# Second attention of a two-layer block: the last head group run by query tile, and its first k projection run by token tile

**Trace summary.** The page is one execution under the profiler, slowest core; times in us unless marked ns, Lnnn a source line. Parts: engine busy times, 40 slices in busy tenths (PEclk is TensorE's granted clock), DMA queues, the critical chain, the costliest instruction groups (busy, mean ns, idle before and its releaser), DMA issues.

```text
span 548.8 us, 11202 instructions; the slowest of 8 cores (541.0 to 549.1 us)
## 1 busy us (share of the span) xinstructions
PE 444.9 (81%) x4604; PEld 223.0 (41%) x4604; DVE 410.3 (75%) x752; ACT 280.3 (51%) x359; POOL 127.4 (23%) x168
## 2 busy tenths in 40 slices
PE   3596678878678899999999999995648778589997
PEld 2252233333343444444444444454325444235553
DVE  6339788978798878898889973784698994357555
ACT  3243444654458766877668772443656556121110
POOL 3501222648320000000000000606099840000000
PEclk9999578978968899999999999999757778969999
DMA  8933100003101101110110202865122210000000
GB/s 219 287 93 89 30 2 2 3 2 43 44 1 41 40 3 39 41 40 6 38 39 3 59 1 66 257 221 177 46 97 79 90 67 3 0 0 1 2 19 19
DMA packets 29154, 31.69 MB, mean 58 GB/s; under 512 B 12848, under 2 KB 18608, under 8 KB 28848
## 3 DMA queue, kind: packets, MB, share of 16 engines
q1 hardware_dynamic: 28240, 30.40, 19.2%
q10 hardware_dynamic: 864, 0.59, 0.5%
HBM read 26.63 MB, written 0.52 MB: 49 GB/s over the span
## 4 chain that ended last, share of the span: by engine, by line
PE 46%; DVE 31%; issue 7%; SPq 5%; ACT 4%; DMA 4%; POOL 1%; ACTq 1%; DVEq 0%; POOLq 0%
PE turn L1520 11%; PE score L2016 7%; PE turn L892 6%; DVE nf_compared L1198 5%; DVE a_Mx L707 4%; PE score L1231 4%; PE turn L823 3%; PE score L876 3%; DVE nf_am L1104 2%; SPq L533 2%; PE score L862 2%; PE score L2035 2%; DMA select<-in_own_rows 2%; PE score L1236 2%; PE score L848 1%
## 5 line engine op out<-in xcount | busy, mean ns | idle before, releaser
L1208 ACT ACTIVATE nf_compared<-nf_vn,nf_offset 128x1536 f16<-128x1536 f32 x70 | 107.1, 1569 | 1.8 <-DVE ao L766 1.6
L680 ACT ACTIVATE a_PT<-score 128x1024 f32<-128x1024 f32 (+2 forms) x80 | 64.6, 811 | 76.4 <-PE score L876 48.7
L707 DVE TENSOR_REDUCE a_Mx<-score 128x2 f32<-128x256 f32 (+2 forms) x96 | 79.4, 859 | 18.3 <-PE score L848 17.9
L1231 PE MATMUL score<-nf_compared,nf_diag 64*64 64x512 f16 x800 | 73.6, 394 | 12.5 <-DVE nf_compared L1198 8.5
L1198 DVE TENSOR_SCALAR nf_compared<-nf_vn 128x1536 f16<-128x1536 f32 x80 | 75.9, 949 | 0.0
L876 PE MATMUL score<-a_Qst,a_Kst 50*128 50x128 f16 (+5 forms) x256 | 33.5, 306 | 37.7 <-DVE a_Mx L707 17.3
L1236 PE MATMUL score<-nf_compared,nf_diag 64*64 64x256 f16 x800 | 57.4, 274 | 0.0
L1788 POOL TENSOR_TENSOR nf_compared<-nf_compared,arena 128x256 f32<-128x256 f32 (+1 forms) x10 | 8.5, 875 | 192.0 <-DMA nf_compared<-in_w 192.0
L1231 PEld LDWEIGHTS score<-nf_compared,nf_diag 64*64 64x64 f16 x800 | 24.1, 108 | 49.3 <-issue 25.5
L862 PE MATMUL score<-a_Kst,a_Qst 48*128 48x128 f16 (+2 forms) x192 | 34.3, 364 | 11.0 <-DMA a_Qst<-a_qs 5.6
L592 POOL TENSOR_SCALAR_AFFINE_SELECT a_PT<-a_PT 128x256 f32<-128x256 f32 x64 | 30.9, 500 | 52.4 <-ACT a_PT L680 52.0
(11 more groups left out here) (245 smaller groups left out, 1037.8 us busy)
## 6 DMA issues: line engine op xcount, KB each, us to landing
nf_raw<-in_w SPq DMA_DIRECT2D x22, 256.0 KB, 4.0
dq_unit<-in_w SPq DMA_DIRECT2D x5, 1024.0 KB, 12.4
arena<-in_w SPq DMA_DIRECT2D x1, 2816.0 KB, 19.2
w_raw<-in_wqkv SPq DMA_DIRECT2D x4, 512.0 KB, 10.7
xres<-in_w SPq DMA_DIRECT2D x2, 1024.0 KB, 6.0
ao<-in_w SPq DMA_DIRECT2D x2, 1024.0 KB, 8.2
nf_vn<-in_wqkv SPq DMA_DIRECT2D x4, 384.0 KB, 5.1
nf_compared<-in_w SPq DMA_DIRECT2D x3, 512.0 KB, 6.6
```

Source lines behind the costliest of these rows:

```text
L680: act.activation(PT[hh][:, :, chunk_at[c]:chunk_at[c] + chunk_n[c]], score[pair_of["T", s, hh, c]][:, :, 0:chunk_n[c]], ACT.Exp, scale=sca ...
L707: dve.tensor_reduce(Mx[:, u, :, e, qt], score[pair_of["S", g, hh, t]][:, :, s_at[qt]:s_at[qt] + KEYS * (qt + 1)], AX.X, ALU.max).then_inc( ...
L1208: act.activation(signs[made % len(signs)], unit.vn[i % 2][:, :], ACT.Sign, scale=SIGN_LINES[n][0], bias=self.offset[:, n:n + 1]).then_inc( ...
L1231: prod = pe.matmul(bank[a][64 * j:64 * j + 64, :], self.diag[half, first + part, :], mask[half, j * D:(j + 1) * D], **ends)
```

**Timings so far.**

| what | value |
| --- | --- |
| time, median of three runs | 560.74 us (552.47 to 562.64) |
| profiled execution's own time | 551.8 us |
| span in the profile, slowest core (core 6) | 549.1 us, granted clock 0.901 |
| TensorE matmul busy | 444.9 us (81%) |
| VectorE busy | 410.3 us (75%) |
| ScalarE busy | 280.3 us (51%) |
| GpSimd busy | 127.4 us (23%) |
| chain that ended last | PE 46%, DVE 31%, issue 7%, SPq 5%, ACT 4%, DMA 4% |

**Reference program.**

```python
x = x + _L0_attn_ref(_layernorm(x), Wq, bq, Wk, bk, Wv, bv)     # 32 query heads, 16 key heads of 16, causal
x = x + _L0_ffn_ref(_layernorm(x), w1, w2, w3)                  # NF4 weights, silu(gate) * up, down
x = x + _L1_attn_ref(_layernorm(x), Wq, Wk, Wv, Wo)             # rope, 32 query heads, 8 key heads, causal, then Wo
x = x + _L1_ffn_ref(_layernorm(x), w1, w1_scale, w3, w3_scale, w2, w2_scale)  # block-scaled quantised activations
```

```python
q = _rope(q, THETA)
k = _rope(k, THETA)
scores = jnp.einsum('bkgqd,bkmd->bkgqm', qg, k) / np.sqrt(HEAD_DIM)
scores = jnp.where(causal, scores, -jnp.inf)
attn = jax.nn.softmax(scores, axis=-1)
out = jnp.einsum('bkgqm,bkmd->bkgqd', attn, v)
out = out.transpose(0, 2, 1, 3).reshape(b, s, HIDDEN)
return out @ Wo
```

**Patch.** The change touches both attentions and the edge to the second feed-forward. TensorE may start a projection of the first attention once the weight tile that it reads is split, and it may start the k projection of the second attention, now made in token tiles of 128, on the first three input tiles. Row maxima are placed by two DMAs a half set in place of four. In the second attention the q projections of sets 2 and 3 move behind S of set 0, with SyncE's copies for them behind the row copies of set 0. The last set leaves the loop: its T steps take two PSUM pairs in turn in the order of `ORDER`, its V products, transpose back, division and output projection are made query tile by query tile, and the sum, layer norm and quantisation of tile 0 (class `SecondFront`, the old `front` cut in three) stand in its lists. Some splits of the feed-forward weights move too. Blank lines are left out here.

```diff
-                N_ROWS = 16 * MROWS * 2
+                N_ROWS = 16 * MROWS
...
-                AT_QUERY = (NCH + 2, SUB - 2) if NCH == 3 else (2, 4)
+                AT_QUERY = {(-1, NCH + 2): 2, (-1, SUB - 2): 3} if NCH == 3 else {(-1, SUB - 1): 2, (0, 3): 3}
+                FIRST_SPLIT = AT_BACK if NCH == 3 else AT_BACK - 1
...
+                TILED = NCH == 2
+                ORDER = [(0, 0), (0, 1), (1, 0), (1, 1), (2, 0), (3, 0), (2, 1), (3, 1)]
...
+                if TILED:
+                    turns += [("T", LAST, *at) for at in ORDER]
                 pair_of = {step: 2 if step[:2] == ("T", LAST) else n % 3 for n, step in enumerate(turns)}
+                if TILED:
+                    for n, at in enumerate(ORDER):
+                        pair_of["T", LAST, *at] = 1 + n % 2
...
-                        for f in range(2):
-                            for k in range(MROWS):
-                                at = 64 * f + ROWS + k
-                                sp.dma_start(Qst[g ][at:at + 1, 2 * u:2 * u + 2, :].rearrange("k h (q n) -> k (h q) n", n=P),
-                                             msp[f * 2 * NQ:(f + 1) * 2 * NQ, u, k, :]).then_inc(s_rows[u], 16)
+                        for k in range(MROWS):
+                            sp.dma_start(Qst[g][ROWS + k:64 + ROWS + k + 1:64, 2 * u:2 * u + 2, :].rearrange("f h (q n) -> f (h q) n", n=P),
+                                         msp[:, u, k, :]).then_inc(s_rows[u], 16)
...
-                        if s < 0:
+                        if s < 0 and NCH == 3:
                             stack(sp, 2, 0)
                             stack(sp, 2, 1)
                         if s >= 0:
                             rows(s, 1)
+                        if s == 0 and NCH == 2:
+                            stack(sp, 2, 0)
+                            stack(sp, 2, 1)
                         if s + 1 < NG:
                             rows(s + 1, 0)
-                        if s < 0:
+                        if s == (0 if NCH == 2 else -1):
                             stack(sp, 3, 0)
                             stack(sp, 3, 1)
-                        side.sync(sp, s)
+                        if s == 0 and NCH == 2:
+                            side.sync(sp, -1)
+                        if s >= 0 or NCH == 3:
+                            side.sync(sp, s)
...
+                    if TILED:
+                        last_exp(0)
+                        last_exp(1)
+                        side.w.high(act, 10, 0)
+                        last_exp(2)
+                        out_t(LAST - 1, 1)
+                        last_exp(3)
+                        evacuate(0)
+                        side.w.high(act, 10, 1)
+                        evacuate(1)
+                        last_exp(4)
+                        last_exp(5)
+                        last_exp(6)
+                        evacuate(2)
+                        out_t(LAST, 0)
+                        last_exp(7)
+                        side.w.high(act, 11, 0)
+                        evacuate(3)
+                        side.w.high(act, 11, 1)
+                        out_t(LAST, 1)
+                        evacuate(4)
...
+                    if TILED:
+                        split_max(LAST, 1)
+                        norm(LAST - 1, 0)
+                        side.w.low(dve, 10, 0)
+                        norm(LAST - 1, 1)
+                        side.w.low(dve, 10, 1)
+                        norm_tile(0)
+                        side.front.sums(dve, 0)
+                        norm_tile(1)
+                        side.front.normalise(dve, 0)
...
                 @block.tensor
                 def _(pe):
-                    entered(pe)
+                    side.begin(pe)
...
+                    def project_k_by_tile():
+                        to = enter(("k", 0))
+                        for m in range(QT):
+                            if m == QT - 1:
+                                entered(pe)
+                            at = slice(m * P, (m + 1) * P)
+                            for k in range(DT):
+                                for i, (w, xx) in enumerate(((wh, xT_hi), (wh, xT_lo), (wl, xT_hi))):
+                                    last = pe.matmul(to[:, at], w[:, k, D:D + P], xx[:, k, at],
+                                                     start=(k == 0 and i == 0), stop=(k == DT - 1 and i == 2))
+                        last.then_inc(s_kp, 1)
...
+                    def weigh_tile(tile):
+                        to = enter(("av", LAST, tile))
+                        reach(pe, s_exp, LAST * SUB + (6, 8)[tile])
+                        kts = [kt for kt in range(QT) if QSTEP * kt < (tile + 1) * P]
+                        for w in range(2):
+                            for kt in kts:
+                                lo, hi = max(QSTEP * kt, tile * P), (tile + 1) * P
+                                for f in range(2):
+                                    for e in range(2):
+                                        at = 32 * (2 * f + e)
+                                        last = pe.matmul(to[at:at + 32, w * P + lo - tile * P:(w + 1) * P],
+                                                         V[:, LAST % NKG, kt, kv_of(LAST, f, 2 * w + e), :],
+                                                         PT[2 * w + e][:, f, pt_at[kt] + lo - QSTEP * kt:pt_at[kt] + hi - QSTEP * kt],
+                                                         start=(kt == 0), stop=(kt == kts[-1]))
+                                if w == 1 and kt == kts[-1]:
+                                    last.then_inc(s_av, 1)
+                                yield
...
-                        q = itertools.chain(project(2, 0), project(3, 0))
+                        q = itertools.chain(project(2, 0), project(3, 0) if NCH == 3 else ())
                         for n in range(SUB):
-                            do(q, 3 if NCH == 3 else 6)
+                            if NCH == 3 or n > AT_BACK:
...
+                        elif NCH == 2:
+                            late = project(3, 0)
+                            do(late, 6)
...
-                        do(project(0, 1))
+                        project_k_by_tile()
...
+                    entered(pe)
...
+                    if TILED:
+                        last_scores_t(0)
+                        max_t(LAST, 1)
+                        last_scores_t(1)
+                        back(LAST - 1, 0)
+                        late = weigh(LAST - 1, 1)
+                        do(late, 1)
+                        last_scores_t(2)
+                        do(late)
+                        last_scores_t(3)
+                        transpose(0)
+                        back(LAST - 1, 1)
+                        multiply(0, 0)
+                        transpose(1)
+                        last_scores_t(4)
+                        multiply(1, 0)
+                        last_scores_t(5)
+                        last_scores_t(6)
+                        transpose(2)
+                        do(weigh_tile(0))
+                        last_scores_t(7)
+                        back(LAST, 0)
+                        late = weigh_tile(1)
+                        do(late, 4)
+                        transpose(3)
+                        multiply(2, 0)
+                        multiply(3, 0)
+                        do(late)
+                        multiply(0, 1)
+                        back(LAST, 1)
+                        multiply(1, 1)
+                        multiply(2, 1)
+                        transpose(4)
+                        multiply(3, 1)
+                        side.front.transpose(pe, 0, enter(("in", 0)))
+                        side.front.places = x_of["in", 0], x_of["wt", 4]
...
+                def before_last(e):
+                    e.wait_ge(norm2.s_lo, QT - 1)
+                    e.wait_ge(s_sello, QT - 1)
...
+            def multiply(self, pe, g, t):
+                if (g, t) == (0, 0):
+                    pe.wait_ge(self.s_ld, 16)
                     reach(pe, both("a_max"), NG * HH * OT_)
                     reach(pe, both("a_exp"), (NG - 1) * HH * len(CHUNKS[TOWN]))
-                reach(pe, both("a_norm"), 6 * (g + 1))
-                wait(pe, self.s_e, g)
-                for t in range(OT_):
-                    last = pe.transpose(self.TR[:, t * P:(t + 1) * P], ao1[:, t, g * P:(g + 1) * P], ident[:, :])
-                last.then_inc(self.s_t, 1)
-            def evacuate(self, act, g):
-                act.wait_ge(self.s_t, g + 1)
-                act.activation(self.aoT[:, g, :, :].rearrange("p t n -> p (t n)"), self.TR[:, 0:TOWN], ACT.Copy).then_inc(self.s_e, 1)
-            def multiply(self, pe, g):
-                if g == 0:
-                    pe.wait_ge(self.s_ld, 16)
-                pe.wait_ge(self.s_e, g + 1)
-                for t in range(OT_):
```

(105 more changed lines are left out.)

156 lines of the change are left out of this document (98 added, 58 removed).

**After the run.** New time over old: 0.9704, so faster.

| what | before | after |
| --- | --- | --- |
| median of four runs | 556.61 us (551.41 to 562.64) | 535.06 us (534.03 to 536.46) |
| ratio after to before, 95% interval | | 0.9704 (0.9682 to 0.9725) |
| profiled execution's own time | 551.8 us | 535.03 us |
| span of the slowest core (core 6 in both) | 549.1 us | 533.0 us |

Disturbed runs, two of the kernel before above 560 us and the one in which the experiment on a later weight load was profiled, shift the medians and are left out of the ratios; so kernels are compared here by their ratio to the kernel before as run beside them, and by stretches of the trace taken as the median of eight cores. A ratio lower by 0.01 is 5.5 us.

The account below looks back on a forecast made before the run. Waits between engines, no single engine, bound the changed parts. Terms 3 + 3 + 9 + 1 + 6 + 2 = 24 us, kept as 21 to 24 us from 551.8 or 560.74 us, gave 534 us, range 523 to 546.

Parts of the forecast that it names:

- The four terms ahead of the last set: First attention's q 3 us, second attention's k 3 us, set 0's reordering 9 us, fewer row copies 1 us.
- the tail: Last transpose back to first gate product, 12.03 us in series: 6 us hidden, 2 us more from a faster gate step.
- 6 us hidden: Between last transpose back and first gate product: tile 0's series runs while TensorE works on tile 1, hiding 6 of 12 us.
- 2 us for the clock: First gate step, 7.52 us at a low clock after idling, should come near its later like's 5.2 us.
- the new order of set 0: Second attention: q projections, query copies and a weight load moved behind; second row copy 14 us sooner, 9 us counted.
- k by token tile: Head of second attention: three quarters of the k projection's 4.26 us can run before the last input tile; 3 us off.
- The early q projection of the first attention: First attention's head: q and k projections stand 8.06 us on the chain; starting q weight tile by weight tile takes 3 us off.
- Half as many row copies: Row copies of the maxima: half as many give about 1 us where one ends a wait.

**Why the forecast time held, and its parts did not.**

The forecast was 534 us in a range of 523 to 546 us; measured were 535.06 us. That the two lie 1.1 us apart is in part luck. The terms were added up to a cut of 21 to 24 us, against a base between 551.8 and 560.74 us. The real base is near 551.4 us (535.06 / 0.9704), and the real cut 16.3 us. The four terms ahead of the last set were counted at 16 us and gave 6.0 us (ratio 0.9892 with the tail put back); the tail was counted at 8 us and gave 10.4 us.

**The main cause is the tail: the last set, output projection and front of the second feed-forward run by query tile.** With this part alone put back, the kernel took 547.33 us, 0.0188 of the time before more than the changed kernel by the ratios, 10.4 us of the 16.3. The stretch from the last set's first exponential to the first gate product went from 30.65 to 21.10 us. The larger share is that sum, layer norm and quantisation of tile 0 run under TensorE's work on tile 1: with tile 0's last output product moved to the end of that work, 6.4 us came back. The forecast counted 6 us hidden and 2 us for the clock. This one overlap gave 4.35 us of stretch and 2.3 us behind it, and from before to after the last exponential to the gate product shrank by 5.42 us and the part behind by 1.36 us: the forecast was right in kind, with some 6.7 us for its 8. What the forecast missed is the last set's T steps, which it counted as nothing: two PSUM pairs let TensorE write the next scores while ScalarE reads, 2.05 us when put back alone. Some 1.9 us more between the last set's first and last exponential are not assigned.

**The clock followed.** The forecast called TensorE nearly idle ahead of the first gate step. It was busy 5.12 of 12 us before, 3.3 us of them in the output products of both tiles, and the granted clock in that step was 0.70, part of it at 1.2 GHz; now it is busy 5.41 of 7.4 us and the clock stays at 2.4 GHz. The first 24 gate products took 5.35 us in place of 7.52 us on the slowest core (median of the eight cores 6.95 us). With the overlap removed they took 7.48 us.

**The wrong step: the new order of set 0, counted at 9 us.** The change moves the q projections of sets 2 and 3, and the copies for them, behind the row maxima and row copies of set 0. It was worth 1.2 us by the stretches and 1.6 us by the ratios, whose intervals overlap, so that no gain at all is not excluded; 9 us are. The row copies do leave earlier (391.26 against 398.68 us), but the second one lands 7.7 us sooner behind the last input tile by the median of the cores (10.3 us on the core that the forecast had read, where it landed latest), not 14 us. The first exponential came 4.3 us closer to the first maximum, 3.0 us of it by the order. The forecast took the release of one wait for time off the end, and behind that wait stood other things. The sets that follow still took 15.6 to 18.3 us each. The early weight scaling on GpSimd slowed VectorE ahead of the first maximum: 18.78 us, where the old order with its scaling put back took 17.20 us. The difference is that of three VectorE instructions, which took 2.86 us in all beside the scaling and 1.27 us without it (core 4). And set 1 grew by 1.84 us, because two weight loads of 1 MB now leave just ahead of its second row copy, which took 7.30 us to land. With one of these loads issued behind that copy, set 1 took 15.66 us, and the ratio fell to 0.9644. The forecast saw a row copy behind a weight load in the profile before, and did not ask where the loads would stand in the new order.

**Also wrong: k by token tile, counted at 3 us.** With the projection whole, the kernel took 536.03 us, ratio 0.9690 against 0.9704: no difference. Two things took the gain. TensorE works its list in order, and the last input tile's transposes and row selection stand ahead of all four tiles' products, so the three early ones only fill the 1.13 us that TensorE otherwise waits for the last tile's split, and k is copied 1.6 us sooner, not 3. (The 4.26 us of before, the projection's time on the chain, were at a granted clock of 0.65: the same 12 wide products took 2.76 us at 1.00 when the projection was put back whole.) And with k ready sooner, VectorE's copies of it fall into GpSimd's fills: 2.46 us in place of 1.20 us with k whole, and 0.88 us where nothing ran beside them. That leaves 0.3 us ahead of the first maximum and nothing later. The Trainium skill, page "SBUF — State Buffer", section "Who interferes with whom", has VectorE and GpSimd share a port pair that one of them holds for a whole instruction, and lists VectorE's copy among those that can take it; the trace agrees: the first copy starts 1.47 us ahead of the fill's end, ends 0.27 us behind it, and takes 1.74 us. By the same section a VectorE instruction with two SBUF inputs contends with a GpSimd one that reads SBUF; here two such took 1.01 and 1.15 us beside GpSimd's scaling, and 0.42 us each before.

**The early q projection of the first attention, counted at 3 us,** measured 3.0 us to the first exponential (56.7 against 53.6 us, and 52.7 to 54.0 us in the six other kernels that have it); it was read from the traces and not put back by itself. It takes 8.06 us of projections off the chain, and stops where GpSimd's fills, from 20.42 to 28.7 us, end last instead.

**Half as many row copies, counted at 1 us,** were not tried alone. In the kernel with the old order of set 0 put back they are what differs from before between the first maximum and the first exponential, apart from moved weight splits: 14.41 us against 15.72 us. Sets 0 to 2 took 1.9 us longer there, so no gain of them is seen at the last set.

**What to carry to other kernels.**

Where the last stage ends in a series of small steps on several engines (divide, project, sum, normalise, quantise), cutting it by output tile and putting tile 0's series under tile 1's matrix work can hide about half of the series (12.03 us went to 5.78 us here), and keeps what the clock would lose. When a wait is taken away, look for the second one on the same path, and lay out anew what shares a queue or a port with it: large loads beside small urgent copies, and GpSimd's fills and scalings beside VectorE's copies and two-input work. Before moving a product ahead, check what stands ahead of it in its engine's list.

**What was not expected of the hardware.**

- A row copy of 2 KB took 1.5 to 1.6 us to land with no load ahead of it, and 5.6 to 8.5 us on the eight cores behind two 1 MB loads issued in the 2 us or so ahead of it.
- GpSimd's fill of f16 lines stretched two VectorE copies of 32x512 f32 to 2.46 us on all eight cores, where they took 0.88 us alone; the row maxima, which read PSUM, kept their length beside GpSimd's scaling (0.68 us for 128x512 f32 either way).
